# Moving a cast to ScalarE in one skewed feed-forward loop, and spreading the weight decode in the other

## What was changed

In the first loop ScalarE makes the high half of the product (hidh) right after the Silu and squares mid of the same unit behind it; VectorE keeps that cast in the second loop only. In the second loop the decode steps, which stood in two of four units, stand in all four, and the cast of the weights to their high half comes two units later.

```diff
@@ scalar, first loop
                 if n == 0:
                     xt_high(2, [1])
-                else:
-                    squares(n - 1)
-            squares(len(ORDER0) - 1)
+                act.wait_ge(f["pair_free"], n + 1)
+                if n >= 2:
+                    act.wait_ge(*down_of(f, ORDER0, n - 2))
+                split_hi(hidh[:, n % 2, :], mid[:, n % 2, :]).then_inc(f["hi_done"], 1)
+                squares(n)
@@ scalar, second loop
-                if n >= 2 and (n + 6) % 4 == 0 and 2 <= (n + 6) // 4 < JT1:
-                    high_weights((n + 6) // 4)
+                if n % 4 == 0 and 2 <= (n + 4) // 4 < JT1:
+                    high_weights((n + 4) // 4)
@@ vector, hidden_rows
-                dve.wait_ge(f["pair_free"], n + 1)
-                if n >= 2:
-                    dve.wait_ge(*down_of(f, order, n - 2))
-                dve.tensor_copy(hidh[:, n % 2, :], mid[:, n % 2, :]).then_inc(f["hi_done"], 1)
+                if f is fs[1]:
+                    dve.wait_ge(f["pair_free"], n + 1)
+                    if n >= 2:
+                        dve.wait_ge(*down_of(f, order, n - 2))
+                    dve.tensor_copy(hidh[:, n % 2, :], mid[:, n % 2, :]).then_inc(f["hi_done"], 1)
@@ vector, second loop
                 j, at = (unit + 8) // 4, unit % 4
-                if 2 <= j < JT1 and at == 0:
-                    for step in range(3):
-                        codes(j, step)
-                if 2 <= j < JT1 and at == 1:
-                    for o in range(2):
-                        scaled(j, o)
+                if 2 <= j < JT1:
+                    if at < 2:
+                        codes(j, at)
+                    elif at == 2:
+                        codes(j, 2)
+                        scaled(j, 0)
+                    else:
+                        scaled(j, 1)
```

## The computation

```python
# layer 0
gu = jnp.einsum('bsd,hd->bsh', x, wq_gu)
gate, up = jnp.split(gu, 2, axis=-1)
h = jax.nn.silu(gate) * up
hn = rms_norm(h)
out = jnp.einsum('bsh,dh->bsd', hn, wq_p)
# layer 1
vals = NVFP4_LUT[idx]
vals = vals.reshape(N, K // block, block) * scales[:, :, None]
...
gate = jnp.einsum('th,nh->tn', xt, Wg)
up = jnp.einsum('th,nh->tn', xt, Wu)
inter = gelu * up
out = jnp.einsum('tn,hn->th', inter, Wd)
```

## Where the time went without the edit

| what | value |
| --- | --- |
| time, median of 3 | 405.35 us |
| the profiled execution's own time, and its span | 406.45 us, 404.7 us |
| mean granted TensorE clock | 0.863 |
| busy: PE, DVE, ACT, POOL | 352.3, 281.8, 146.0, 100.2 us |
| stretch of the first loop, 149 to 204 us: busy PE, DVE, ACT, POOL | 49.75, 46.99, 23.99, 23.94 us |
| stretch of the second loop, 262 to 402 us: busy PE, DVE, ACT, POOL | 135.97, 99.94, 29.81, 24.56 us |
| mean of one: cast hidh, low half hidl, square, low weights sll | 759, 712, 626, 3508 ns |
| PE's waits for hidl from 264 us on | 2.9 us in 2, the longest 2.4 us |

### One profiled run, no edit

The page is one execution under the profiler, slowest core; times in us unless marked ns, Lnnn a source line. Parts: engine busy times, 40 slices in busy tenths (PEclk is TensorE's granted clock), DMA queues, the critical chain, the costliest instruction groups (busy, mean ns, idle before and its releaser), DMA issues.

```text
span 404.7 us, 5606 instructions
## 1 busy us (share of the span) xinstructions
PE 352.3 (87%) x2191; PEld 293.3 (72%) x2200; DVE 281.8 (70%) x522; ACT 146.0 (36%) x225; POOL 100.2 (25%) x74
## 2 busy tenths in 40 slices
PE   7889456689998877999977977979999999999995
PEld 5778335466667755877876856768888888888884
DVE  2674698865335688799876299787967869676344
ACT  4565533545663183354324421533122131221110
POOL 1190220411110022355535432233031130311000
PEclk9969755655555999899969988989999999999999
DMA  7700210100000040001000000022012020000003
GB/s 249 270 2 0 78 53 6 48 28 26 28 0 2 2 150 7 1 16 64 1 2 0 2 0 0 2 79 78 13 66 75 5 78 2 1 2 0 2 0 104
DMA packets 7977, 15.56 MB, mean 38 GB/s; under 512 B 912, under 2 KB 3344, under 8 KB 7952
## 3 DMA queue, kind: packets, MB, share of 16 engines
q1 hardware_dynamic: 6176, 13.77, 10.7%
q10 hardware_dynamic: 1776, 1.44, 1.1%
HBM read 14.16 MB, written 1.05 MB: 38 GB/s over the span
## 4 chain that ended last, share of the span: by engine, by line
PE 62%; DVE 22%; issue 8%; ACT 3%; POOL 3%; another core or an unknown queue 1%; DVEq 0%; POOLq 0%; ACTq 0%
PE ps L1229 10%; PE ps L1230 10%; PE ps L1233 7%; PE ps L1247 6%; PE ps L1248 5%; PE ps L1119 4%; PE ps L1250 4%; DVE mx L746 4%; DVE stats L679 2%; PE ps L1155 2%; PE ps L1091 2%; DVE xtl L703 2%; PE ps L1006 2%; PE ps L1114 2%; PE ps L1007 2%
## 5 line engine op out<-in xcount | busy, mean ns | idle before, releaser
L857 DVE TENSOR_TENSOR mid<-ps,gact 128x512 f32<-128x512 f32 x48 | 33.1, 689 | 41.7 <-PE ps L1233 34.4
L1229 PE MATMUL ps<-xth,slh 128*128 128x512 f32 x128 | 51.2, 400 | 0.0
L637 ACT ACTIVATE gact<-ps 128x512 f32<-128x512 f32 x32 | 19.1, 595 | 88.9 <-PE ps L1233 88.9
L1230 PE MATMUL ps<-xtl,slh 128*128 128x512 f32 x128 | 51.0, 399 | 0.0
L1233 PE MATMUL ps<-xth,sll 128*128 128x512 f32 x128 | 51.0, 398 | 0.0
L419 POOL TENSOR_TENSOR sll<-wf,slh 128x1536 fp32r<-128x1536 f32 x8 | 28.1, 3508 | 82.1 <-ACT slh L442 82.1
L1247 PE MATMUL ps<-slh,hidh 128*128 128x256 f32 x128 | 36.5, 285 | 2.9 <-DVE hidl L864 2.9
L862 DVE CAST hidh<-mid 128x512 fp32r<-128x512 f32 x48 | 36.4, 759 | 1.6
L1248 PE MATMUL ps<-slh,hidl 128*128 128x256 f32 x128 | 36.1, 282 | 0.0
L1250 PE MATMUL ps<-sll,hidh 128*128 128x256 f32 x128 | 36.1, 282 | 0.0
L864 DVE TENSOR_TENSOR hidl<-mid,hidh 128x512 fp32r<-128x512 f32 x48 | 34.2, 712 | 1.7
(11 more groups left out here) (169 smaller groups left out, 870.9 us busy)
## 6 DMA issues: line engine op xcount, KB each, us to landing
traw<-in_tern SPq DMA_DIRECT2D x12, 256.0 KB, 2.8
packed<-in_packed SPq DMA_DIRECT2D x8, 384.0 KB
scl<-in_scl SPq DMA_DIRECT2D x8, 384.0 KB
ct<-in_ctx SPq DMA_DIRECT2D x2, 512.0 KB, 7.0
x<-in_x ACTq DMA_DIRECT2D x2, 512.0 KB, 12.1
out<-x SPq DMA_DIRECT2D x4, 256.0 KB, 2.5
w<-in_w SPq DMA_DIRECT2D x1, 768.0 KB, 8.9
w<-in_w SPq DMA_DIRECT2D x1, 640.0 KB, 10.5
```

Source lines behind the costliest of these rows:

```text
L857: dve.tensor_tensor(mid[:, n % 2, :], bank[2 * (n % 2) + 1], gact[:, n % 2, :], ALU.mult).then_inc(f["pair_free"], 1)
L1229: pe.matmul(out, wts[0], xth[:, e, cols(c)], start=(e == 0), stop=False)
L1230: mm = pe.matmul(out, wts[0], xtl[:, e, cols(c)], start=False, stop=last and passes == 2)
```

## Forecast, written ahead of the run

The prediction took TensorE to bound the second loop (units of 4.22 us) and VectorE the first (about 3.04 us with a decode step). It summed 405.35 + 6 - 1 = 410.3 us, within 403.5 to 413.5.

## Timing with the edit

The kernel now needs 3.6% more time.

After the change the kernel takes 419.97 us (median of 4 runs, 418.52 to 420.31) against 405.26 us before; the ratio is 1.036, with a 95% interval of 1.033 to 1.040.

What follows compares the result with a forecast made beforehand.

Steps and rivals of the forecast that it cites:

- Second loop, mechanism: Second loop: POOL's subtraction starts at 2.05 us, VectorE's cast just behind at 2.13 us, so the cast ends at 5.85 us.
- Second loop, size: Second loop: TensorE stalls about 1.0 us for the low half, six times, so 6 us are lost.
- Second loop, spreading the decode frees nothing that TensorE waits for: Second loop: VectorE is well ahead of TensorE, so spreading its decode gains nothing; no time was put on it.
- First loop: the step that failed: First loop: VectorE loses its cast, gaining 0.15 us in each of eight units, partly taken back; together perhaps 1 us gained.
- First loop, one early stall traded for another: First loop, start: the first cast stands behind the transposes' copies, trading one early stall for another; no size of its own.
- The strongest way to the other side: Second loop: the cast issues ahead of POOL, no stall; first loop's gain alone, about 403 us; faster overall had 0.18.

## Looking back

### Why the prediction was right about the direction and wrong about the size

The main cause: in both loops the change moved an instruction of POOL to a start 0.05 to 0.07 us ahead of an instruction of VectorE, which then waited for the whole of POOL's. A cast of 0.43 us became 3.71 us six times in the second loop (131.90 to 139.63 us), and decode steps of 0.95 us became 2.06 us in the first (57.23 to 63.01 us). With the meeting avoided in the first loop, by a square made one unit later, and shortened in the second, by a subtraction cut in three, the units of the first loop start 2.90 us apart instead of 3.98 us, four units of the second take 16.88 us instead of 18.18 us, and the two loops take 53.32 and 128.85 us.

- *Second loop, mechanism: right.* I said that POOL's subtraction for the weights would start 0.08 us ahead of VectorE's cast of the product and hold it to its own end; the trace has 0.07 us, and the low half ready 6.57 us after the Gelu's start, where I had about 6.6 us. The Trainium skill, in "SBUF — State Buffer", section "Who interferes with whom", states that VectorE and GpSimd share a pair of SBUF ports, that an instruction which uses it (a cast in one of VectorE's two-port modes, or one with two SBUF inputs) holds it as an exclusive lock to its end, and that issue order decides who blocks; by that rule the cast waits as it does here, and the trace agrees (3.71 us beside 0.43 us).
- *Second loop, size: 6 us forecast, 7.7 us measured.* The term was the stall of 1.0 us in each of six groups of four units; it measured 1.30 us. I let TensorE want the low half 5.62 us after the Gelu's start, counting the down products from the start of the VectorE product. They start earlier: before the change they began 5.42 us after it (281.92 to 287.34 us). The other 0.1 us is the first matmul after the stall: the next one starts 0.23 us behind it, where 0.12 us lie between the starts of the others.
- *Second loop, spreading the decode frees nothing that TensorE waits for: not tested by itself.* No run spread the decode and left ScalarE's cast of the weights in its place. Beside the later cast it did matter: with the decode left in two of four units the loop took 142.24 us, and with the decode spread 139.63 us.
- *First loop: the step that failed.* I forecast 0.15 us gained in each unit with a decode step, about 1 us in all, and 5.8 us were lost. The forecast took only the cast out of VectorE's order and kept the 0.95 us of the decode step; it gave the square's new place no price. I did not follow the square: placed behind the cast, it ends later, POOL's addition starts behind it, and that addition met the decode step. The first loop's part of the change with the square put one unit later has units 2.90 us apart against 3.08 us, about the gain that I had forecast; as it was, they were 3.98 us apart. So the direction of the whole was right by the second loop alone: for the first I had the wrong sign.
- *First loop, one early stall traded for another: right.* ScalarE's first cast now stands behind its copies of the transposes, and VectorE sits idle for 3.11 us until it is done. From the first product to the fifth it takes 14.85 us instead of 15.96 us, which shows no gain: traces with the loop's old code have 14.80 to 16.99 us.
- *The strongest way to the other side* that I named was that in the second loop VectorE's cast would issue ahead of POOL's subtraction by those hundredths of a microsecond, so that no stall arises. It did not happen in any of the six groups.

The sum was 405.35 + 6 - 1 us; with the measured terms it would have been 405.35 + 7.7 + 5.8 = 418.9 us, against 419.97 us.

### What to carry to other kernels

When a change moves an instruction on VectorE or POOL, list for each of the two engines what the other one starts in that moment, also for instructions that the change only drags along (here a square on ScalarE, and POOL's addition behind it). A wait of this kind is not shown as idle time: it lengthens the waiting instruction, so look for a group whose mean grew while its shape stayed. If the meeting can't be avoided, cut POOL's instruction into pieces, so that each of VectorE's instructions in the chain waits for a short one; two halves were not enough here (the second loop still took 138.53 us), because the chain has two such instructions, the cast and the low half.

### What the runs showed of the hardware that was not expected

- The decode steps, scalar_tensor_tensor and tensor_tensor on 128x768 int32 with both operands in SBUF, wait for POOL like the cast (2.06 us beside 0.95 us). The product mid, which reads one operand from PSUM, does not: before the change it took 0.69 us at 176.99 us, inside an addition of POOL that ran from 176.60 us for 1.63 us. This agrees with the Trainium skill, "SBUF — State Buffer", section "Who interferes with whom", by which an instruction of VectorE with at most one SBUF input, outside its two-port modes, does not contend.
- The wait goes both ways: POOL's addition takes 1.63 us where a decode step was under way at its start (before the change, at 176.60 us), and 1.29 us where POOL came first.
- Between two instructions of POOL that follow each other directly, the waiting instruction of VectorE gets in: the cast took 3.71 us behind one subtraction of 1536 columns, 2.06 us behind the first of two halves of 768, and 1.50 us behind a piece of 512. The next piece of POOL's then held VectorE's next instruction: the low half took 2.21 us behind the second half, where it takes 0.69 us alone.
